# Three changes in an attention and mixture-of-experts kernel: value blocks of three score chunks, a split first product of the experts, and rows of h turned back on TensorE

**Profile.** One profiled execution on the slowest core, in us unless ns is written; L12 is line 12 of the kernel. 1 busy time (PEld: TensorE's weight loads), 2 busy tenths in 40 slices (PEclk: granted clock), 3 DMA queues, 4 the chain that ended last, 5 costly groups with the idle time before them and its releaser, 6 DMA issues. The chain is left out here.

```text
span 1865.2 us, 36688 instructions
## 1 busy us (share of the span) xinstructions
PE 1751.1 (94%) x14142; PEld 779.5 (42%) x14142; DVE 1531.4 (82%) x1964; ACT 1222.3 (66%) x2269; POOL 254.1 (14%) x316
## 2 busy tenths in 40 slices
PE   7999999999999999999999999999999861699997
PEld 4643333333333333333333333333333650366665
DVE  5575899999999999999999999999995678544431
ACT  2325788888888888888888888888888210112121
POOL 0431012100000000000000000000000360242422
PEclk9995899999999999999999999999999965699999
DMA  7550332322222322222332222332200430043432
GB/s 258 190 172 4 81 82 45 53 40 38 51 48 38 55 46 38 39 48 50 50 51 38 36 39 50 56 53 39 38 13 24 163 124 1 23 110 93 115 88 23
DMA packets 88495, 121.43 MB, mean 65 GB/s; under 512 B 23036, under 2 KB 65596, under 8 KB 85228
## 3 DMA queue, kind: packets, MB, share of 16 engines
q1 hardware_dynamic: 79372, 109.22, 26.0%
q0 software_dynamic: 6144, 8.39, 2.7%
q10 hardware_dynamic: 2816, 1.61, 0.3%
HBM read 79.35 MB, written 38.54 MB: 63 GB/s over the span
## 5 line engine op out<-in xcount | busy, mean ns | idle before, releaser
L219 DVE TENSOR_REDUCE pmax<-ps 128x2 f32<-128x1024 f32 x1024 | 1233.1, 1220 | 59.2 <-PE ps L212 46.9
L828 ACT ACTIVATE pt<-ps 128x512 f32<-128x512 f32 x2048 | 1111.1, 597 | 187.3 <-PE ps L877 147.8
L877 PE MATMUL ps<-qp,kp 50*128 50x512 f32 x2048 | 761.5, 451 | 0.3 <-ACT pt L828 0.3
L212 PE MATMUL ps<-kp,qp 48*128 48x512 f32 x2048 | 736.5, 457 | 2.7 <-DVE pmax L219 2.7
L890 PE MATMUL ps<-pt,v_st 128*32 128x256 f32 x8192 | 665.2, 397 | 0.1
L877 PEld LDWEIGHTS ps<-qp,kp 50*128 50x128 f32 x2048 | 318.7, 188 | 418.4 <-ACT pt L828 359.1
L890 PEld LDWEIGHTS ps<-pt,v_st 128*32 128x32 f32 x8192 | 164.1, 108 | 373.9 <-ACT pt L828 315.6
L212 PEld LDWEIGHTS ps<-kp,qp 48*128 48x128 f32 x2048 | 291.5, 188 | 42.8 <-issue 28.9
L1388 ACT ACTIVATE ao<-ps,b_col 128x512 f32<-128x512 f32 x64 | 44.0, 687 | 192.0 <-PE ps L1512 192.0
L202 POOL CAST m_parts<-rowmax_t 128x32 fp32r<-128x32 f32 x64 | 13.5, 211 | 885.3 <-DVE rowmax_t L231 885.3
L1512 PE MATMUL ps<-stage_b,v_all 128*128 128x512 f32 x256 | 118.7, 611 | 1.5 <-DVE stage_b L1404 1.5
(11 more groups left out here) (184 smaller groups left out, 771.3 us busy)
## 6 DMA issues: line engine op xcount, KB each, us to landing
kp<-k_parts SPq DMA_DIRECT2D x186, 128.0 KB, 4.5
v_all<-L_ffn_w SPq DMA_DIRECT2D x16, 1024.0 KB, 7.8
qp<-q_parts SPq DMA_DIRECT2D x186, 64.0 KB, 4.1
q_parts<-pt SPq DMA_DIRECT2D x16, 512.0 KB, 2.7
k_parts<-pt SPq DMA_DIRECT2D x16, 512.0 KB, 3.0
o_rows<-o_sb SPq DMA_DIRECT2D x64, 128.0 KB, 1.7
m_rows<-m_parts SPq DMA_DIRECT2D x256, 2.0 KB
ao<-o_rows SPq DMA_DIRECT2D x64, 64.0 KB, 2.0
```

The costliest lines, as they stand in the source:

```text
L212: last = nc.tensor.matmul(slot[:, half * CH:(half + 1) * CH], qp[rows, r, a * P:(a + 1) * P], kp[rows, r, c * CH:(c + 1) * CH], start=True ...
L219: v.reduce_max(pmax[:, u % 2, 2 * k:2 * k + 2], slot.rearrange("p (f t) -> p f t", f=2), AX.X).then_inc(groups_out, 1)
L828: nc.scalar.activation(pt[:, s % PTS, half * CH:(half + 1) * CH], bank(n % SCORE_BANKS), ACT.Exp, scale=SCALE).then_inc(scores_out, 1)
L877: mm(bank(n % SCORE_BANKS), kp[rows, h % NBUF, kt * P:(kt + 1) * P], qp[rows, h % NBUF, f * CH:(f + 1) * CH], start=True, stop=True).then_ ...
```

**Timings so far.**

- time, median of 3: 1854.62 us (1854.11 to 1871.89)
- profiled execution: 1866.98 us, span 1865.2 us
- TensorE matmul busy: 1751.1 us (94%)
- VectorE busy: 1531.4 us (82%)
- ScalarE busy: 1222.3 us (66%)
- GpSimd busy: 254.1 us (14%)
- mean granted TensorE clock: 0.952 of full

**Computes.**

```python
x = L0_attn_x                                  # (2, 2048, 256), fp32
sa, ca, ga, sb, cb, gb = modulation of c       # from silu(c) @ wmod; |ga|, |gb| held at 0.25 or more
h = layernorm(x) * (1 + ca) + sa
q = (h @ W_q + b_q) @ W_s; k = h @ W_k + b_k; v = h @ W_v + b_v        # 16 heads of 16
attn = softmax(q k^T / 4); x = x + ga * ((attn v) @ W_o + b_o)
h = layernorm(x) * (1 + cb) + sb
xf = h.reshape(-1, 256)                        # 4096 rows
scores = softmax(xf @ router_w + router_b)     # 8 experts
G, idx = top_k(scores.T, 512)                  # each expert takes its 512 best rows
toks = xf[idx]
h1 = relu(toks @ w1 + b1)                      # 256 -> 1024, per expert
eo = h1 @ w2 + b2                              # 1024 -> 256
y = zeros.at[idx].add(eo * G);  x = x + gb * y
```

**Change tried.** It has three parts. In attention the value matmuls come in blocks of three score chunks (a unit's first block has two), two blocks behind the scores; a chunk that stands alone in its step takes matmuls of 128 columns instead of 256. The groups of maxima come two and one in alternate blocks, the output strips are ordered by half, and one more group and the first score step run inside the projection. In the experts the loops are written out, and from expert 2 on the first product is three fp32r products of high and low parts (ScalarE takes the high part of weights and tokens, GpSimd the low part of the weights, VectorE that of the tokens). In the stage of h, GpSimd's two passes are gone; TensorE turns the finished h back into rows, and ScalarE copies them out.

```diff
-LAG = 3
+EARLY = 3
+EARLY_GROUPS = 25
+BLOCK = 3
+DELAY = 2
+UNIT_CHUNKS = 2 * KT
+BLOCKS = -(-UNIT_CHUNKS // BLOCK)
+FIRST_BLOCK = UNIT_CHUNKS - (BLOCKS - 1) * BLOCK
+QB = CH // 4
+PLAIN = 2
...
-                def weigh(s):
-                    u, kt = divmod(s, KT)
+                def weigh(block):
+                    u, b = divmod(block, BLOCKS)
...
-                    pe.wait_ge(scores_out, (s + 1) * 2)
-                    for j in range(4):
-                        last = mm(acc[32 * j:32 * (j + 1), :], v_st[:, h % NBUF, kt, :],
-                                  pt[:, s % PTS, j * STRIP:(j + 1) * STRIP], start=kt == 0, stop=kt == KT - 1)
+                    ready = chunks_of(block)
+                    pe.wait_ge(scores_out, ready[-1] + 1)
+                    for s in sorted({n // 2 for n in ready}):
+                        kt = s % KT
+                        halves = [n % 2 for n in ready if n // 2 == s]
+                        first, many = halves[0], len(halves)
+                        probs = pt[:, s % PTS, first * CH:(first + many) * CH].rearrange("p (h t) -> p h t", h=many)
+                        for j in range(4):
+                            last = mm(acc[32 * j:32 * (j + 1), first * QB:(first + many) * QB], v_st[:, h % NBUF, kt, :],
+                                      probs[:, :, j * QB:(j + 1) * QB], start=kt == 0, stop=kt == KT - 1)
                     last.then_inc(pv_done, 1)
 
-                for s in range(STEPS):
-                    first = (s - LAG) % KT == 0
-                    if s >= LAG and not first:
-                        weigh(s - LAG)
-                    scores(s, 0)
-                    if s >= LAG and first:
-                        weigh(s - LAG)
-                    if AHEAD + s < STEPS:
-                        next_group(AHEAD + s)
-                    scores(s, 1)
-                for s in range(STEPS - LAG, STEPS):
-                    weigh(s)
+                next_group(EARLY_GROUPS)
+                for s in range(1, EARLY):
+                    for half in range(2):
+                        scores(pe, s, half)
+                blocks = UNITS * BLOCKS
+                group, chunk = EARLY_GROUPS + 1, 2 * EARLY
+                for block in range(DELAY, blocks):
+                    weigh(block - DELAY)
+                    b = block % BLOCKS
+                    many = FIRST_BLOCK if b == DELAY else BLOCK
+                    twice = b != DELAY and (b == 0 or b > DELAY and b % 2 == 1) or block == 2 * DELAY
+                    for n in range(many):
+                        if n == (0 if twice or b == DELAY else 1) and group < STEPS:
+                            next_group(group)
+                            group += 1
+                        scores(pe, *divmod(chunk, 2))
+                        chunk += 1
+                    if twice and group < STEPS:
+                        next_group(group)
+                        group += 1
+                for block in range(blocks - DELAY, blocks):
+                    weigh(block)
...
-                        nc.gpsimd.tensor_tensor(h2_c[:, par], xn2[:, par], mod_row[:, b_of(n), 2, :].broadcast_to([P, CT, D]),
-                                                ALU.mult).then_inc(xn2_read, 1)
-                        pool.wait_ge(xn2_read, n + 3)
-                        nc.gpsimd.tensor_tensor(h2_c[:, par], h2_c[:, par], mod_row[:, b_of(n), 1, :].broadcast_to([P, CT, D]),
-                                                ALU.add).then_inc(h2_ready, 1)
...
+                def take_rows(n, par):
+                    act.wait_ge(rows_turned, n + 1)
+                    act.wait_ge(h2_stored[par], n // 2 * 16 + 16)
+                    for half in range(2):
+                        nc.scalar.copy(h2_c[:, par, 2 * half:2 * half + 2, :],
+                                       bank(half).rearrange("p (t d) -> p t d", d=D)).then_inc(h2_ready, 1)
...
+                def turn_rows(n, par):
+                    if n > 0:
+                        pe.wait_ge(h2_ready, n * 2)
+                    for t in range(CT):
+                        for k in range(KD):
+                            last = nc.tensor.transpose(bank(t // 2)[:, t % 2 * D + k * P:t % 2 * D + (k + 1) * P],
+                                                       h2_t[:, par, k, t * P:(t + 1) * P], ident[:])
+                    last.then_inc(rows_turned, 1)
...
+        def take_w1_high(act, e):
+            act.wait_ge(weights_in[e % 2], e // 2 * 32 + 32)
+            nc.scalar.copy(w1_h[e % 2], w1_sb[e % 2]).then_inc(w1_high, 1)
...
+            def take_w1_low(pool, e):
+                pool.wait_ge(w1_high, e - PLAIN + 1)
+                nc.gpsimd.tensor_tensor(w1_l[:, e % 2], w1_sb[e % 2], w1_h[e % 2].bitcast(F32),
+                                        ALU.subtract).then_inc(w1_low, 1)
...
+            def experts(body):
+                for e in range(E):
+                    body(e, e // 2, e % 2, e + 2 < E)
...
                     def body(e, i, par, more):
                         pe.wait_ge(weights_in[par], i * 32 + 32)
+                        if e >= PLAIN:
+                            pe.wait_ge(w1_low, e - PLAIN + 1)
                         pe.wait_ge(tok_out, e * 2 + 4)
+                        pairs_of = [(w1_sb[par], tok_f[par])] if e < PLAIN else [
+                            (w1_h[par], tok_h[:, par]), (w1_h[par], tok_l[:, par]), (w1_l[:, par], tok_h[:, par])]
+                        products = [(w, t, k) for k in range(KD) for w, t in pairs_of]
                         for f in range(NF):
 
                             pe.wait_ge(hid_out, e * NF + (f + 1))
-                            for k in range(KD):
-                                last = mm(bank(2 + f % 2), w1_sb[par][:, k, f * P:(f + 1) * P], tok_t[:, par, k, :],
-                                          start=k == 0, stop=k == KD - 1)
+                            for i, (w, t, k) in enumerate(products):
+                                last = mm(bank(2 + f % 2), w[:, k, f * P:(f + 1) * P], t[:, k, :],
+                                          start=i == 0, stop=i == len(products) - 1)
                             last.then_inc(hid_full, 1)
                             if more and f % 2 == 1:
                                 sum_list(e + 2, f // 2)
```

More of the change, by code:

```diff
@@ L342, in project_sp @@
             for n in range(chunks):
+                if n == chunks - 1:
+                    place_maxima(sp, 0)
                 for u in range(4):
@@ L354, in project_sp @@
                         load_rows(sp, head, slice(head * HD, (head + 1) * HD), slice(0, T), u - 1)
-                    if n == chunks - 1 and u == 1:
-                        place_maxima(sp, 0)
         def project_pool(pool):
@@ L431, in project_act @@
                     root(3)
+                if n == NCH:
+                    act.wait_ge(rstd_ready, 1)
+                    nc.scalar.activation(nwt[:, 1, 0:1], nwt[:, 1, 0:1], ACT.Exp, scale=0.0)
         def project_dve(dve):
@@ L541, in project_dve, with scores @@
                     normalise(n + 2)
+        def scores(pe, s, half):
+            u, kt = divmod(s, KT)
+            h, f = divmod(u, HALVES)
+            n = s * 2 + half
+            if kt == 0 and half == 0:
+                pe.wait_ge(maxima_in[u % 2], (u // 2 + 1) * 32)
+            if n == 0:
+                pe.wait_ge(minus_in, 16 * 2 * NBUF)
+            if n == 2:
+                pe.wait_ge(low_done, chunks * 4 - 1)
+            if n >= SCORE_BANKS:
+                pe.wait_ge(scores_out, n - SCORE_BANKS + 1)
+            rows = slice(HALF * half, HALF * half + MROWS)
+            nc.tensor.matmul(bank(n % SCORE_BANKS), kp[rows, h % NBUF, kt * P:(kt + 1) * P],
+                             qp[rows, h % NBUF, f * CH:(f + 1) * CH], start=True, stop=True).then_inc(scores_full, 1)
         def project_pe(pe):
@@ L657, in project_pe @@
                 for half in range(2):
+                    if n == chunks - 1:
+                        scores(pe, 0, half)
                     values(n, half)
@@ L672, in adaln_moe_block, with blocks_until, chunks_of @@
             acc = bank(7)[:, 0:STRIP]
+            def blocks_until(n):
+                u, c = divmod(n, UNIT_CHUNKS)
+                return u * BLOCKS + (c - FIRST_BLOCK) // BLOCK + 2
+            def chunks_of(block):
+                u, b = divmod(block, BLOCKS)
+                end = u * UNIT_CHUNKS + FIRST_BLOCK + b * BLOCK
+                return range(end - (BLOCK if b else FIRST_BLOCK), end)
             def group_slot(n):
-                return bank(3 + 2 * (n % 2), 2)
+                return bank(5 - 2 * (n % 2), 2)
             def inverse(v, f):
@@ L711, in load_output @@
                     rows = slice((g % HG) * HD, (g % HG + 1) * HD)
-                    cols = slice(f * TH, (f + 1) * TH)
                     strips = o_dram[u].rearrange("(j r) c -> r j c", r=32)
                     sp.wait_ge(o_stored[u % 2], (u // 2 + 1) * 16)
```

(114 more changed lines are left out.)

31 lines of the change are left out of this document (16 added, 15 removed).

**Outcome.** Run time went down by 2.9%.

The kernel after the change takes 1805.35 us (median of 4, 1804.53 to 1807.04) against 1854.36 us before: a ratio of 0.9714, interval 0.9657 to 0.9771, or 49 us less. The forecast was 1793 us, 62 us less.

A forecast was written before the change was run, and what follows sets the result against it. It took TensorE and VectorE to end almost together in attention, VectorE's reduction limiting after the change, and TensorE alone to bound the experts. Attention 15 + 3, experts 40 and h 4 us sum to 62 us less: 1793 us, range 1766 to 1826.

The forecast's parts named there:

- forecast 18 us: Attention stage: about 15 us of VectorE's idle time won, plus 3 us from earlier first scores and the stretch after the last reduction.
- VectorE as the limit: Middle of attention: with TensorE needing 1.1 us a step, VectorE's reduction becomes the limit.
- The 15 us counted as won on VectorE: Attention: half to two thirds of VectorE's 2.6% idle time won, about 15 us of 1240.
- TensorE's saving a step, 0.14 us: Attention: rarer changes between score and value matmuls take TensorE's step from 1.24 to an estimated 1.1 us.
- forecast 40 us: Experts: the split first product saves 4 x 6 + 2 x 8 = 40 us over six experts.
- the forecast used 24: Experts' first product: 24 fp32r matmuls with all rows should last 4 to 8 us, say 6, against 14.4 for 16 fp32.
- 8.4: Experts: us less for each of six experts from the split first product, before waits for one-hot masks.
- such a wait, at 2.4 us: Four of the experts: some 2.4 us of the saving go into waiting for the one-hot masks.
- forecast 4 us: Stage of h: removing GpSimd's two passes relieves VectorE, but eight extra transposes a chunk and the longer end leave 4 us.

**Why the prediction was right in direction, and which steps missed.**

The main cause of the 49 us is attention, which gave 31 us of them: 23 us come with the value blocks of three chunks and their order of groups, which shorten a unit from 20.14 to 19.77 us, and 8 us with the early first scores, with which the loop began at the full TensorE clock. With blocks of two (three blocks behind the scores, one group of maxima a block) the kernel took 1828.13 us against 1805.35 us: 22.8 us. With the first scores put back at the head of the loop as well, it took 1836.14 us: 8.0 us more for the start. With blocks of three kept, the late first scores cost only 2.8 and 1.4 us in two sets of runs, so the share of the start hangs on how long the clock stays low, and that changes from run to run. The last 18.2 us, from 1836.14 us to the 1854.36 us of before, are the experts and the stage of h (16.0 and 1.8 us in the traces); with the experts' first product alone put back to fp32 the kernel took 1817.96 us, so the split is 12.6 us of them. The total forecast, 62 us, was 13 us too high: attention gave 13 us more than forecast, the experts 24 and the stage of h 2 us less. That the total came out this near is in part luck.

- **Attention: forecast 18 us, measured 31.** The forecast had TensorE's step fall from 1.24 to 1.1 us, because TensorE changes between score and value matmuls a third less often, and VectorE's reduction limit the loop from there. VectorE as the limit was wrong. With VectorE's reduction cut to 640 of 1024 columns (which took VectorE from 575.69 to 402.54 us busy in 600) the kernel took 1797.69 us, only 7.7 us less. The 15 us counted as won on VectorE were also below the forecast's own words: half to two thirds of 2.6% of 1240 us are 16 to 21 us. The term mis-sized is TensorE's saving a step, 0.14 us, which no row gave.

What a unit of attention lost and won is told here in means of the traces from 250 to 1350 us. A unit of before has sixteen stretches of value matmuls, 0.569 us each; after, it has ten of 0.787 us and one of 0.569 us. That is 0.66 us less a unit, 0.04 us a step, so the rarer changes did save. Most of it went back: the half-row matmuls (scores and groups) between the value matmuls come in lots of five and seven, 0.923 and 1.207 us, where three lots of four take 2.01 us, so five such pairs cost 0.58 us more a unit. In before three of them took as long as four (0.67 us); so it is likely, but not shown by a run, that the one without a partner on the other half of the rows is the cost. What is left of the 0.37 us won a unit is 0.29 us at its end, where before had a lot of five and one of three, 1.63 us in place of 1.34 us for two of four. The kernel with blocks of two lost as much there in another way, by a wait for ScalarE's copy of the output (0.23 us a unit). So the gain of 23 us lies more at the ends of the units than in the steps.

The end of a unit before the change, a lot of five and, from 629.97 us, one of three:

```profile
628.45 0.50 PE L877 MATMUL ps<-qp,kp 50*128 50x512 f32 x1
628.45 0.73 PE L212 MATMUL ps<-kp,qp 48*128 48x512 f32 x2
628.79 0.65 PE L877 MATMUL ps<-qp,kp 50*128 50x512 f32 x2
629.40 0.64 PE L890 MATMUL ps<-pt,v_st 128*32 128x256 f32 x8
629.97 0.50 PE L212 MATMUL ps<-kp,qp 48*128 48x512 f32 x2
630.32 0.40 PE L877 MATMUL ps<-qp,kp 50*128 50x512 f32 x1
630.64 0.64 PE L890 MATMUL ps<-pt,v_st 128*32 128x256 f32 x8
```

At the two clock levels a step of before took 1.24 and 2.16 us, so by my estimate 0.92 us of it scales with the clock and 0.32 us doesn't. Two blocks (three steps) of after took 3.66 us and, in an execution in which the clock was low there, 6.45 us: 0.93 us a step scales and 0.29 us doesn't. These are value matmuls at the clock of 0.50: first those that open two steps of before, then, with blocks of three and late first scores, those that open every second block:

```profile
147.12 1.08 PE L890 MATMUL ps<-pt,v_st 128*32 128x256 f32 x8
...
149.28 1.08 PE L890 MATMUL ps<-pt,v_st 128*32 128x256 f32 x8
```

```profile
159.05 1.51 PE L921 MATMUL ps<-pt,v_st 128*32 128x256 f32 x16
...
165.50 1.51 PE L921 MATMUL ps<-pt,v_st 128*32 128x256 f32 x16
```

The Trainium skill says in "TensorEngine Tiling (Array Packing)", Key Properties, that changing the tiling mode drains TensorE. The traces agree so far as some 0.3 us of a step, by the estimate above, doesn't scale with the clock and as rarer changes saved 0.66 us a unit; how much of either is the drain they don't show.

- **The start of attention: not in the forecast.** In the profiled execution of before the clock stood at 0.50 from about 143 to 197 us; the 25 steps of that stretch took 0.92 us longer each, 23 us in all. TensorE had just waited 0.79 us for a reduction and 0.28 us for ScalarE; the first scores had begun only at 138.92 us (after the change at 136.17 us). With late first scores after the change it waited 1.25 and 0.51 us there, with early ones only the 0.51 us; that these waits let the clock fall is argued, not shown. The page's row of clocks by slice shows the dip, but the forecast read only the middle of the stage and had it begin at about 182 us, where its first value matmul is at 143.23 us. Executions of before ran from 1846.42 to 1872.71 us and had a lower mean clock the longer they took (0.965 to 0.949), so the fall's length likely differs from one to the next, and the profiled one had a long one. With early first scores the fall at the start of the loop stayed out: the profiled execution kept 1.00, and so did those with blocks of two and with the shorter reduction; in the one with fp32 products it fell earlier, at 136 us inside the projection, and was back at 143 us. With late first scores it came back in each of three traces, for 3.5, 13 and 37 us (in that of 13 us it had also been at 0.50 for some 3 us inside the projection). What sets its length is open. The Trainium skill's "TensorE: Matmul & The Clock Gate", What's actually happening, has the array's clock at one of two levels by how busy TensorE has been; the traces agree on the levels, 0.50 and 1.00, but in that of before it stayed at 0.50 for 54 us with TensorE's records full.

- **The experts: forecast 40 us, measured 16.** The failed step is a count. An fp32 first product is 16 matmuls, 13.73 us; three products in place of one make 48, and the forecast used 24. Its price for one, 0.25 us, was near the measured 0.23 (48 in 11.07 us). So an expert wins 2.66 us, not 8.4. Where list work runs along, it wins 1.98 us against fp32 products in the same loops, since TensorE waits 0.58 us for the first one-hot mask, and with those not at all; the forecast had such a wait, at 2.4 us (before the change it was already 0.30 to 0.57 us in most of these experts). GpSimd's split of the weights, 4.52 us an expert, cost no time on the chain. In the traces the experts won 16.0 us, the split 12.6 us by the run without it; part of the rest goes with the written-out loops: an expert with fp32 products and list work takes 30.29 us there, 30.7 us before.

- **The stage of h: forecast 4 us, measured 1.8.** VectorE's 4-element operation fell from 1165 to 170 ns when GpSimd's passes were gone, as forecast, though no run took out the passes alone. From its first square root to its last the stage became 10.4 us shorter (57.0 to 46.6 us), but its first one came 3.6 us later (16.1 us after the end of attention for 12.5) and the end, now through TensorE and ScalarE, 5.0 us later (17.6 us for 12.6).

**What to carry to other kernels.**

Before pricing a split fp32 product, count its instructions as the loop writes them: three products in place of one triple the matmuls, and at 0.23 us for 0.86 us each that saves a fifth, not three fifths. Read the granted clock over the whole stage, its start above all, and not only in a steady stretch; a clock that falls in a stage's first microseconds can stay low for tens more. An engine with a few per cent of idle time isn't next to limit a loop until the other's new time has been worked out with its fixed costs; shortening its work alone, as here with the reduction, tells it in one run. And when a loop of units becomes shorter, look for the gain in the steady steps and at the ends of the units apart: here 0.29 of the 0.37 us a unit lay at the ends.

**What the runs showed that was not expected.**

TensorE's clock, once at 0.50, can stay there while TensorE is full: for 54 us in the profiled execution of before, with steps of two scores, a group and value matmuls back to back, and for 37 us in one with blocks of three. In others of the same program it was back after 3.5 us. The records of TensorE call all of this busy: 10.00 us of every 10.
